# First feed-forward phase of a two-layer block: transposes moved from TensorE to the DMA, normalisations to ScalarE

## What was changed

It acts on phase b alone (`crossbar=True`; phase d shares the code and keeps its path; `skew` is false in phase b).

- The hidden rows (6 and 7 blocks of 128 columns) and the inputs of every tile but the first are transposed by `dma_start_transpose` from SBUF to SBUF, issued by SyncE; TensorE's transposes of them and ScalarE's copies out of PSUM go. The transposed inputs have two buffers.
- x and y are normalised by ScalarE (scale rstd, bias -mean x rstd, which GpSimd computes) instead of VectorE.
- The second half of the hidden row is rounded by ScalarE, not GpSimd.
- ScalarE and GpSimd quantise the input of tile n+1 during tile n, ScalarE behind the first SiLU; before, they did that of n+2 at the end of tile n. `xq_f` shares the buffer of `xn`.
- VectorE takes the moments of input n+2 between the two halves, and the y of a tile before the maximum of input n+2.
- TensorE's order in tile n is now: products of n, transposes of the normalised y of n-2, last product of n-1.

```diff
-    ffn = ffn_program(nc, d, t, width, biased, ternary, src, dst, w_scale, [area[i] for i in range(4)])
+    ffn = ffn_program(nc, d, t, width, biased, ternary, src, dst, w_scale, [area[i] for i in range(4)], crossbar=True)
...
-    x_ln, xn, xq_f = (t.sb(n, [P, D]) for n in ("x_ln", "xn", "xq_f"))
+    x_ln, xn = (t.sb(n, [P, D]) for n in ("x_ln", "xn"))
+    xq_f = xn if crossbar else t.sb("xq_f", [P, D])
     xq = t.sb("xq", [P, D], BF16)
-    xqT = t.sb("xqT", [P, KC, P], BF16)
+    xqTs = [t.sb(f"xqT{i}", [P, KC, P], BF16) for i in range(1 + crossbar)]
+    nbias = t.sb("nbias", [P, 1]) if crossbar else None
...
+        def load_x(n):
+            sp.wait_ge(ln["xn"], n)
+            sp.dma_start(x_ln[:, :], x_t[n]).then_inc(loaded["x"], 16)
+
+        def turn_x(n):
+
+            sp.wait_ge(ln["xq"], n + 1)
+            if n > 1:
+                sp.wait_ge(full["up"], 2 * (n - 1))
+            sp.dma_start_transpose(xqT_of(n)[:, :, :], xq[:, :]).then_inc(turned["x"], 16)
+
+        def turn_hq(n):
+
+            if n > 0:
+                sp.wait_ge(full["y"], n)
+            sp.wait_ge(hs["hq"], n + 1)
+            sp.dma_start_transpose(hqT[:, 0:LO, :], hq[:, 0:LO * P]).then_inc(turned["lo"], 16)
+            sp.wait_ge(hs["hq1"], n + 1)
+            sp.dma_start_transpose(hqT[:, LO:HC, :], hq[:, LO * P:width]).then_inc(turned["hi"], 16)
+
+        def crossbar_tile(n, k):
+            front, mid, late, _, prep = parts(k)
+            if n == 0:
+                load_x(2)
+            if not skew and n + 3 < NT:
+                load_x(n + 3)
+            if late:
+                sp.wait_ge(done["ynT"], n - 1)
+                sp.dma_start(d["xnT"][n - 2], ynT[:, :, :]).then_inc(storedT, 16)
+            row = n - 2 if skew else n - 1
+            if 0 <= row < NT:
+                sp.wait_ge(done["y"], row + 1)
+                sp.dma_start(out_t[row], y[:, :]).then_inc(stored, 16)
+            if n == 0 or row >= 0:
+                if row + 1 < NT:
+                    sp.dma_start(x_res[:, :], x_t[max(row + 1, 0)]).then_inc(loaded["res"], 16)
+            if skew and n == NT:
+                sp.wait_ge(done["y"], NT)
+                sp.dma_start(out_t[NT - 1], y[:, :]).then_inc(stored, 16)
+            if n == 0:
+                turn_x(1)
+            if skew and n + 3 < NT:
+                load_x(n + 3)
+            if skew and prep:
+                turn_x(n + 2)
...
+            if front and not (skew and n == NT - 1):
+                turn_hq(n)
+            if not skew and prep:
+                turn_x(n + 2)
...
+        def rows_T(n):
+            for c in range(KC):
+                mm = pe.transpose(y_T[:, c * P:c * P + P], yn[:, c * P:c * P + P], ident[:, :])
+            mm.then_inc(full["ynT"], 1)
+
+        def crossbar_front(n, k):
+            front, mid, late, _, _ = parts(k)
+            if front:
+                if n > 0:
+                    pe.wait_ge(turned["x"], 16 * n)
+                else:
+                    pe.wait_ge(done["xqT"], 1)
+                for half_no in range(2):
+                    for w, a, name in ((w_gate, 0, "gate"), (w_up, 1, "up")):
+                        if not biased and n == 0 and (half_no, a) != (1, 0):
+                            continue
+                        if n > 0:
+                            pe.wait_ge(done[name], 2 * n - 1 + half_no)
+                        if skew and n > 1 and (half_no, a) == (1, 1):
+                            pe.wait_ge(done["y"], n - 1)
+                        if not biased and n > 1 and (half_no, a) == (0, 1):
+                            pe.wait_ge(done["y"], n - 1)
+                        if not biased and n > 2 and (half_no, a) == (1, 0):
+                            pe.wait_ge(done["ynT"], n - 2)
+                        if half_no == 0 and n == 0:
+                            pe.wait_ge(loaded[name], 16)
+                        if a == 1 and n == 0 and up_free is not None:
+                            pe.wait_ge(up_free[0], up_free[1 + half_no])
+                        products(half_no, w, a, xqT_of(n)).then_inc(full[name], 1)
+                    if skew and half_no == 0 and n > 1:
+                        pe.wait_ge(done["up"], 2 * n)
+                        last_product(n - 2)
+            if late:
+                pe.wait_ge(lny["yn"], n - 1)
+                if front:
+                    pe.wait_ge(done["gate"], 2 * n + 2)
+                else:
+                    pe.wait_ge(done["ynT"], n - 2)
+                rows_T(n)
...
+        def last_product(row):
+
+            if row == 0:
+                pe.wait_ge(loaded["down"], 16)
+            if skew and row == NT - 1:
+                pe.wait_ge(done["hqT_lo"], 1)
+            else:
+                pe.wait_ge(turned["lo"], 16 * (row + 1))
+            for c in range(HC):
+                if c == LO:
+                    if skew and row == NT - 1:
+                        pe.wait_ge(done["hqT_hi"], 1)
+                    else:
+                        pe.wait_ge(turned["hi"], 16 * (row + 1))
+                mm = pe.matmul(y_ps, hqT[:, c, :], w_down[:, c, :], start=(c == 0), stop=(c == HC - 1))
+            mm.then_inc(full["y"], 1)
...
+            if mid and not skew:
+                if front:
+                    pe.wait_ge(done["up"], 2 * n + 1)
+                else:
+                    pe.wait_ge(done["y"], n - 1)
+                last_product(n - 1)
...
+        def normalise_x(n):
+            act.wait_ge(ln["nb"], n + 1)
+            act.wait_ge(ln["xq"], n)
+            act.activation(xn[:, :], x_ln[:, :], ACT.Identity, bias=nbias[:, :], scale=rstd[:, :]).then_inc(ln["xn"], 1)
+
+        def normalise_y(row):
+            act.wait_ge(lny["nb"], row + 1)
+            if row > 0:
+                act.wait_ge(full["ynT"], row)
+            act.activation(yn[:, :], y[:, :], ACT.Identity, bias=y_nbias[:, :], scale=y_rstd[:, :]).then_inc(lny["yn"], 1)
+
+        def crossbar_tile(n, k, between):
+            front, mid, late, _, prep = parts(k)
+            if front:
+                if n > 0:
+                    act.wait_ge(hs["prod"] if biased else done["up"], 2 * n)
+                for half_no in range(2):
+                    if biased:
+                        act.wait_ge(done["gate"], 2 * n + half_no + 1)
+                        act.activation(hid(gate, half_no), hid(gate, half_no), ACT.Silu).then_inc(hs["silu"], 1)
+                    else:
+                        act.wait_ge(full["gate"], 2 * n + half_no + 1)
+                        act.wait_ge(ln["dq"], n + 1)
+                        act.activation(hid(gate, half_no), halves(area[2 * half_no]), ACT.Silu, scale=x_dq[:, 0:1]).then_inc(done["gate"], 1)
+                    if half_no == 0 and between is not None:
+                        between()
+                    if skew and prep and half_no == (0 if n else 1):
+                        normalise_x(n + 2)
+                    if not skew and half_no == 0 and 1 <= n < NT - 1:
+                        quantise_x(n + 1, 2)
+            if skew and prep:
+                quantise_x(n + 2, 2)
+            if late:
+                normalise_y(n - 2)
+            if not skew and prep:
+                normalise_x(n + 2)
+            if late:
+                if n > 2:
+                    act.wait_ge(storedT, 16 * (n - 2))
+                act.wait_ge(full["ynT"], n - 1)
+                act.copy(flat(ynT), y_T).then_inc(done["ynT"], 1)
+            if front:
+                act.wait_ge(hs["inv"], n + 1)
+                for half_no in range(2):
+                    act.activation(hid(h, half_no), hid(h, half_no), ACT.Identity, bias=magic, scale=h_inv[:, :]).then_inc(hs["hq_f"], 1)
+                if not (skew and n == NT - 1):
+                    act.wait_ge(hs["hq_f"], 2 * n + 2)
+                    if n > 0:
+                        act.wait_ge(turned["hi"], 16 * n)
+                    act.activation(hid(hq, 1), hid(h, 1), ACT.Identity, bias=minus_magic).then_inc(hs["hq1"], 1)
...
+            if crossbar:
+                nb = nbias if chain is ln else y_nbias
+                pool.wait_ge(chain["rstd"], n)
+                pool.tensor_scalar(nb[:, :], mom[:, 0:1], r[:, :], -1.0, ALU.mult, ALU.mult).then_inc(chain["nb"], 1)
...
+                if 1 <= n < NT - 1:
+                    round_x(n + 1, 2)
+                if prep:
+                    rstd_of(ln, moments, var, rstd, n + 3)
+            if front and not (skew and n == NT - 1):
+                pool.wait_ge(hs["hq_f"], 2 * n + 1)
+                if n > 0:
+                    pool.wait_ge(turned["lo"], 16 * n)
+                    pool.wait_ge(turned["hi"], 16 * n)
+                pool.tensor_tensor(hid(hq, 0), hid(h, 0), magic.unsqueeze(2).broadcast_to([P, 2, Q4]),
+                                   ALU.subtract).then_inc(hs["hq"], 1)
+            if skew and n + 3 < NT:
+                rstd_of(ln, moments, var, rstd, n + 4)
```

(178 more changed lines are left out.)

36 lines of the change are left out of this document (24 added, 12 removed).

## The computation

```python
x = x + _L0_xattn_ref(_layernorm(x), ctx_2048, ...)      # linear attention
x = x + _L0_ffn_ref(_layernorm(x), w_gate, w_up, w_down) # the phase that is changed
x = x + _L1_xattn_ref(_layernorm(x), ctx_2048, ...)      # softmax attention
x = x + _L1_ffn_ref(_layernorm(x), ...)                  # second feed-forward, with biases

def _L0_ffn_ref(x, w_gate, w_up, w_down):
    def weight_quant(w):
        scale = 1.0 / jnp.clip(jnp.mean(jnp.abs(w)), EPS, None)
        return jnp.clip(jnp.round(w * scale), -1.0, 1.0) / scale
    def act_quant(x):
        scale = 127.0 / jnp.clip(jnp.max(jnp.abs(x), axis=-1, keepdims=True), EPS, None)
        return jnp.clip(jnp.round(x * scale), -128.0, 127.0) / scale
    def bitlinear(x, w):
        return jnp.einsum('bsd,od->bso', act_quant(x), weight_quant(w))
    gate = jax.nn.silu(bitlinear(x, w_gate))
    up = bitlinear(x, w_up)
    return bitlinear(gate * up, w_down)
```

## Where the time went without the edit

| | |
|---|---|
| time, median of 3 runs | 1755.67 us (1752.79 to 1757.34) |
| the profiled execution | 1753.26 us, span 1751.5 us |
| TensorE busy | 1670.3 us (95%) |
| VectorE busy | 1283.5 us (73%) |
| ScalarE busy | 1043.4 us (60%) |
| GpSimd busy | 835.9 us (48%) |
| phase b, first to last SiLU | 339.3 to 511.9 us |

### Its profile

How to read it: one execution, slowest core, us unless ns; L and a number is a source line. 1 busy time by engine, 2 the same in 40 slices (tenths; PEclk the granted TensorE clock), 3 DMA queues, 4 the chain that set the end, 5 groups by cost and what they waited for, 6 DMA issues and landing times.

```text
span 1751.5 us, 29464 instructions
## 1 busy us (share of the span) xinstructions
PE 1670.3 (95%) x9988; PEld 1352.9 (77%) x9988; DVE 1283.5 (73%) x2805; ACT 1043.4 (60%) x2094; POOL 835.9 (48%) x870
## 2 busy tenths in 40 slices
PE   7999999899888999999999999999999999889997
PEld 6999999655456888988889888888888888744443
DVE  4333666488677687797878878778787777789996
ACT  4654555366566566675656656656576565556665
POOL 1111111255466546365453644635546354358886
PEclk9999999899998999999999999999999999899999
DMA  8754666522443211214212123131223311232121
GB/s 291 280 233 188 239 248 259 212 90 96 141 135 137 85 61 53 92 49 152 66 61 84 49 86 133 49 97 48 74 71 121 97 48 64 87 132 73 55 73 43
DMA packets 94082, 203.67 MB, mean 116 GB/s; under 512 B 8336, under 2 KB 42128, under 8 KB 89616
## 3 DMA queue, kind: packets, MB, share of 16 engines
q1 hardware_dynamic: 93968, 202.22, 33.0%
HBM read 157.23 MB, written 44.96 MB: 115 GB/s over the span
## 4 chain that ended last, share of the span: by engine, by line
PE 52%; DVE 7%; POOL 6%; issue 3%; ACT 1%; DVEq 0%; POOLq 0%
PE c_A L65 17%; PE c_D L65 8%; PE c_C L65 5%; PE c_B L65 5%; PE c_B L1468 3%; POOL d_h L1067 2%; PE c_C L1468 2%; PE c_C L1459 2%; PE c_D L1459 2%; PE d_ps L882 2%; PE c_A L1459 2%; PE c_B L1459 1%; DVE d_up L1136 1%; POOL d_x_res L1074 1%; DVE d_gate L1133 1%
## 5 line engine op out<-in xcount | busy, mean ns | idle before, releaser
L1635 ACT ACTIVATE c_probs<-c_probs,c_n_bias,c_q_scale 128x384 f32<-128x384 f32 (+1 forms) x256 | 192.5, 754 | 173.8 <-DVE c_n_bias L1903 172.0
L1774 POOL TENSOR_TENSOR c_k_sse<-c_k_ss,c_consts 128x2 f32<-128x2 f32 x64 | 12.5, 195 | 444.1 <-DVE c_k_ss L1858 444.0
L1914 DVE TENSOR_SCALAR c_probs<-c_probs,c_p_inv 128x384 f32<-128x384 f32 (+1 forms) x256 | 104.7, 452 | 4.6
L65 PE MATMUL c_D<-c_wq_hi,c_xnT_hi 128*128 128x512 f32 x256 | 105.8, 413 | 0.0
L65 PE MATMUL c_D<-c_wq_hi,c_xnT_lo 128*128 128x512 f32 x256 | 100.5, 392 | 0.0
L65 PE MATMUL c_D<-c_wq_lo,c_xnT_hi 128*128 128x512 f32 x256 | 99.8, 390 | 0.0
L1854 DVE TENSOR_TENSOR c_oT_lo<-c_A,c_oT_hi 128x512 fp32r<-128x512 f32 x64 | 44.2, 691 | 73.6 <-ACT c_oT_hi L1649 73.4
L65 PE MATMUL c_A<-c_probsT_hi,c_v_hi 128*128 128x512 f32 x224 | 89.5, 399 | 0.0
L65 PE MATMUL c_A<-c_probsT_lo,c_v_hi 128*128 128x512 f32 x224 | 89.0, 397 | 0.0
L65 PE MATMUL c_A<-c_probsT_hi,c_v_lo 128*128 128x512 f32 x224 | 88.9, 397 | 0.0
L1762 POOL TENSOR_TENSOR c_q_rows<-c_q_a,c_q_b 128x512 f32<-128x512 f32 x64 | 82.9, 1295 | 6.9 <-POOL c_q_b L1758 3.8
(11 more groups left out here) (301 smaller groups left out, 5866.9 us busy)
## 6 DMA issues: line engine op xcount, KB each, us to landing
a_ffn_raw<-in_ffn_w SPq DMA_DIRECT2D x8, 3072.0 KB, 17.2
a_ffn_raw<-in_ffn_w SPq DMA_DIRECT2D x8, 2496.0 KB, 10.7
c_raw_xn<-xnT SPq DMA_DIRECT2D x64, 256.0 KB, 3.3
c_raw_ctx<-in_ctxT SPq DMA_DIRECT2D x32, 512.0 KB, 4.8
c_x_res<-xw SPq DMA_DIRECT2D x32, 512.0 KB, 3.7
xw<-c_y SPq DMA_DIRECT2D x32, 512.0 KB, 3.2
ffn_ternary<-a_ffn_out SPq DMA_DIRECT2D x4, 1536.0 KB, 15.2
ffn_ternary<-a_ffn_out SPq DMA_DIRECT2D x4, 1248.0 KB, 8.1
```

The lines of the kernel that those rows point to most:

```text
L65: mm = pe.matmul(out, a, b, start=(k == 0), stop=(k == n - 1))
L1635: ins = act.activation(probs[:, u, j, 0:kb * P], probs[:, u, j, 0:kb * P], ACT.Exp, bias=n_bias[:, u, j:j + 1], scale=q_scale[:, u // 2, h ...
L1914: ins = dve.tensor_scalar(row, row, p_inv[:, u, j:j + 1], None, ALU.mult)
```

## Forecast, written ahead of the run

The prediction took TensorE to bound the first feed-forward phase: 1.15 us off each of 13 steady tiles, 15 us, less 5 us for DMA latency and the last tiles, gave 10 us and 1746 us, range 1736 to 1760 us.

## Timing with the edit

New time over old: 0.9932, so faster.

| | before | after |
|---|---|---|
| time, median | 1755.71 us (1752.79 to 1757.34, 6 runs) | 1741.07 us (1740.06 to 1747.61, 6 runs) |
| ratio to before | | 0.9932, 95% interval 0.992 to 0.9945 |
| profiled execution, span | 1753.26 us, 1751.5 us | 1741.34 us, 1739.6 us |
| TensorE busy | 1670.3 us | 1650.6 us |
| VectorE busy | 1283.5 us | 1262.3 us |

The whole difference of the two traces, 11.9 us, lies in this phase: 339.34 to 543.91 us before, 340.39 to 533.02 us after.

What follows compares the result with a forecast made beforehand.

Steps and rivals of the forecast that it cites:

- the idle TensorE in the late stretch: Last tiles of the first feed-forward phase: TensorE busy only 22.38 of 31 us, one reason for taking off 5 us.
- TensorE as the limit of the steady tile: First feed-forward phase, steady stretch: TensorE, busy 29.66 of 31 us at full clock, sets the tile of 10.5 us.
- the 0.95 us of transposes and 0.23 us of wait: Per tile, leaving TensorE's stream: 13 hidden-row and 4 input transposes, and the last product's wait for ScalarE's copy.
- 15 us over 13 tiles: Gain claimed for the steady tiles of the first feed-forward phase, 1.15 us for each of 13.
- 9.35: Length in us to which a steady tile of 10.5 us could fall.
- neither VectorE nor ScalarE was the limit: First feed-forward phase: VectorE loses two normalisations, ScalarE trades three copies for two normalisations and a rounding; neither limited.
- The DMA's latency: New condition: hidden rows sent at 6.3 us must land before the last product at 9.9 us; plain transfer 3.3 us.
- The slack: 3.6 us between sending the hidden rows (6.3 us) and the last product that needs them (9.9 us).
- The 5 us taken off: Deducted from 15 us for possibly slower transposes and for the last tiles, where next-phase loads queue ahead of the transposes.

## Afterwards

### Why the direction and size came out, and the mechanism did not

**The main cause is the place of one load, which the prediction never priced.** The change was forecast to gain about 10 us, and the kernel went from 1755.71 to 1741.07 us, in the trace 11.9 us. Of these 10.9 lie in the last five tiles. There the kernel before issues the load of the next input behind the loads for the next phase. The input lands late, VectorE stands at its moments (4.33 us in the longest case) ahead of y, and TensorE can't start the first up product, which shares y's PSUM area, for 4.58 us. In the changed kernel ScalarE has normalised an input well before the end of the tile, and SyncE issues the next load a tile earlier in its order: 1.9 to 3.6 us ahead of the tile that uses it, where the kernel before issued it 1.2 to 5.5 us into that tile. VectorE's waits for inputs in the phase are 0.5 us in all instead of 9.1. With that load alone moved ahead in tiles 10 to 13 of the kernel before, and nothing else changed, the kernel took 1742.63 against 1753.77 us, ratio 0.9933, the same as the whole change. There the load gained by its place ahead of the next phase's loads, with which it landed in 3.0 to 3.6 instead of 4.2 to 6.6 us; the changed kernel removes the same waits by having the load in hand earlier. That the early load carries the changed kernel too is read from its waits; no run took it out of the changed kernel. The prediction saw the idle TensorE in the late stretch (22.38 of 31 us) and subtracted for it; it did not ask what that wait was, and whether the change takes it away. The Trainium skill has the rule on the page "DMA: Bandwidth & Descriptors", section "Rules for kernel authors": issue the DMA early, do compute, wait on its semaphore late. By that rule, the traces agree: the input of tile 14, issued late, landed in 4.2 us and cost VectorE 4.33 us of waiting; issued early in the changed kernel, it took 7.2 us to land and cost 0.52 us.

**TensorE as the limit of the steady tile: wrong.** This step of the prediction said that TensorE, busy 29.66 of 31 us, sets the tile, and that the 0.95 us of transposes and 0.23 us of wait come out of it in full, 15 us over 13 tiles. With the hidden rows' transposes taken from TensorE (and the load kept early, and the gated product waiting by halves) the steady tile was 10.48 us, exactly what it was with only the wait by halves changed and all transposes on TensorE, and TensorE waited 1.22 us for y. The limit was a circle of VectorE's y, the first up product, the gated product and the rest of VectorE's tile: 10.49 us, and 10.60 in the looped tiles of the kernel before. TensorE's stream lay just below it, about 10.15 us (an estimate: 10.60 less its two waits of 0.22 and 0.23 us). The wait of 0.22 us for y in the kernel before was the circle's only sign on TensorE.

**What the steady tile then gained.** It went from 10.60 to 9.70 us, not to 9.35. Of these 0.90 us, 0.12 are from another edit: the changed kernel's first ten tiles are unrolled, and unrolled tiles with all the old work took 10.48 us. For the rest, two normalisations of 0.54 us have left VectorE, and y now comes ahead of the maximum of the next input; the transposes have left TensorE. That the second is worth nothing without the first was measured; that the first would be worth no more than 0.1 to 0.3 us without the second is only argued, from the 10.1 to 10.4 us that TensorE's stream would still need (the lower figure is the estimate above; the upper one adds 0.95 us of transposes to the 9.43 us between last products where the changed kernel catches up after a stall). At 9.70 us a third circle is the limit: ScalarE's quantising (2.05 us), its rounding of the second half (0.99), the SiLU (0.93), and VectorE's gated products, maxima and the moments between them. The prediction's remark that neither VectorE nor ScalarE was the limit was thus wrong of VectorE before and of ScalarE after. The nine tiles from the second to the tenth gained 4.6 us in all. One of them lost 1.9 us to a transpose whose issue took 2.25 us of SyncE's queue and whose data the last product awaited for 1.54 us; that product then took 4.65 instead of 2.97 us, as the granted clock was at 0.50 from 418.4 to 421.8 us.

**The DMA's latency: right in size.** The slack was put at 3.6 us and a transpose's landing somewhat above 3.3; the traces show 3.4 and 2.4 us and no wait for the hidden rows in the steady tiles but that one. The 5 us taken off cover two things that lay elsewhere. In the first tile TensorE waits 9.50 us for the transpose of input 1, as SyncE's queue holds it behind the load of input 3, and the tile takes 4.1 us more; with the two issues exchanged the tile came down to 9.72 us. In the last tiles the changed kernel still has two of 12.67 and 12.88 us. There the last product waits 0.74 and 1.90 us for a transpose, beside the next phase's loads, and then runs 4.65 instead of 2.97 us, at a granted clock of 0.50; in the first of the two TensorE has also waited 2.41 us for ScalarE, which works for the next phase. So the five take 55.23 us, no less than the 55.02 us with the load alone, though three of them are as short as 9.7 to 10.3 us.

**The sum.** 10.9 us in the last five tiles (the early load, with what shorter tiles gave and transposes took there), 4.6 in the nine before and 0.6 at the end, less 4.1 in the first, are the 11.9 us of the trace but for the rounding. The forecast of 10 us was near by luck: a gain that was not foreseen, from the load, stood in for one of 15 us of which 4.6 came outside the last tiles.

### What to carry to other kernels

A TensorE that is busy 95% of a stretch can still be tied to another engine: before work is taken off it, follow its smallest waits round the circle, here 0.22 us for y, and see how long that circle is. On an in-order queue the place of a load is a cost of its own: look whether a load with one tile of slack stands behind anything that waits or behind a burst of other issues. A DMA transpose with a wait in front of it delays everything that is queued behind it; with the input's load behind such transposes a kernel took 1783.64 us, and with it ahead of them 1751.02 us. And where TensorE waits, look at the granted clock behind the wait: two stretches at half the clock stood behind such waits in the last tiles before.

### What the runs showed of the hardware

- A transpose from SBUF to SBUF of 128 x 768 or 128 x 896 bf16 landed in 3.4 us and one of 128 x 512 in 2.4 us, median; its issue took 1.2 to 1.3 us of SyncE's queue in most cases and up to 3.1 us, against 0.34 to 0.51 us for nearly every plain transfer of 256 KB. The DMA engines' share rose from 0.29 to 0.76 in the steady stretch.
- In this phase the granted clock of TensorE was at 0.50 (1.2 GHz) in or just behind waits of 1.5 to 9.5 us, for 3.4 us at a time and once, around the wait of 9.50 us, for 13.7 us. Eight up products that start in such a stretch took 2.93 us instead of 1.57, a last product 4.65 instead of 2.97 us. With only the input's load moved ahead in the kernel before, the clock was full from 342 to 530 us, with waits of 1.95 us at most.
- GpSimd can hold up VectorE: in the four kernels in which the first ten tiles of this phase were unrolled and the hidden rows' transposes or the gated product's wait changed, a VectorE operation on two columns took 1.77 us instead of 0.22 and one on 512 columns 2.20 us instead of 0.54 beside a GpSimd operation that had begun first. The y rows of the last phase, whose code no edit touches, spanned 7 to 9 us more there, nearly all of it in the two tiles with such operations. That the blocking is the reason is read from the traces; no run removes it. The Trainium skill's page "SBUF — State Buffer", section "SBUF: two separate sides", tells of a port pair shared by GpSimd and some of VectorE's operations (those in a 2-port mode, and those with two SBUF inputs against a GpSimd operation that reads SBUF), which whoever starts first holds for a whole instruction. By that rule, the traces agree: GpSimd's operation began at 1692.34 us and took 1.90 us, VectorE's began 0.14 us behind it and ended within 0.01 us of it. What shifts VectorE behind GpSimd in those kernels and not in the others stays open: the changed kernel has its tiles unrolled too and doesn't show it.
